# An edge table copied from memory to memory, its two extra columns written as pairs of 8 bytes

## The diff under test

The table's attributes are copied from `edge_attr_128` straight into the first 128 columns of `ea_by_edge`, in ten transfers of up to 5120 rows, all issued on ScalarE's queue without a wait between them. Weight and target are put side by side in an SBUF tile `ends_a` by two activations over all 400 edges of a partition, and written to columns 128 and 129 in four transfers, each of 125 partitions x 100 pairs of 8 bytes. The stage's end waits for all fourteen.

```diff
-        rows_a, ew_a, dst_a = k_.sb("rows_a", [R0, 2, CHUNK, EW]), k_.sb("ew_a", [R0, W0]), k_.sb("dst_a", [R0, W0], I32)
-        a_got, a_put, ends_got, filled = k_.sems("a_got", 2), k_.sems("a_put", 2), k_.sem("ends_got"), k_.sem("filled")
+        ends_a, dst_a = k_.sb("ends_a", [R0, W0, 2]), k_.sb("dst_a", [R0, W0], I32)
+        ew_a = k_.sb("ew_a", [R0, W0])
+        a_put, ends_got, filled = k_.sem("a_put"), k_.sem("ends_got"), k_.sem("filled")
...
-            attributes = w["edge_attr_128"].rearrange("(p t) c -> p t c", p=R0)
-            whole = ea.rearrange("(p t) c -> p t c", p=R0)
-
-            def load(n):
-                act.dma_start(rows_a[:, n % 2, :, 0:C], attributes[:, n * CHUNK:(n + 1) * CHUNK, :]).then_inc(a_got[n % 2], 16)
-
             act.dma_start(ew_a[:, :], w["edge_weight"].rearrange("(p t) -> p t", p=R0)).then_inc(ends_got, 16)
             act.dma_start(dst_a[:, :], w["dst"].rearrange("(p t) -> p t", p=R0)).then_inc(ends_got, 16)
-            load(0)
-            load(1)
+            part = P * CHUNK
+            for at in range(0, w["edge_attr_128"].shape[0], part):
+                n = min(part, w["edge_attr_128"].shape[0] - at)
+                act.dma_start(ea[at:at + n, 0:C], w["edge_attr_128"][at:at + n, :]).then_inc(a_put, 16)
+                puts = at // part + 1
             act.wait_ge(ends_got, 32)
-            for n in range(W0 // CHUNK):
-                s, at = n % 2, slice(n * CHUNK, (n + 1) * CHUNK)
-                act.wait_ge(a_got[s], 16 * (n // 2 + 1))
-                nc.scalar.activation(rows_a[:, s, :, C], ew_a[:, at], ACT.Copy)
-                nc.scalar.activation(rows_a[:, s, :, C + 1], dst_a[:, at], ACT.Copy).then_inc(filled, 1)
-                act.wait_ge(filled, n + 1)
-                act.dma_start(whole[:, at, :], rows_a[:, s, :, :]).then_inc(a_put[s], 16)
-                if n + 2 < W0 // CHUNK:
-                    act.wait_ge(a_put[s], 16 * (n // 2 + 1))
-                    load(n + 2)
-            for s in range(2):
-                act.wait_ge(a_put[s], 16 * (W0 // CHUNK // 2))
+            nc.scalar.activation(ends_a[:, :, 0], ew_a[:, :], ACT.Copy)
+            nc.scalar.activation(ends_a[:, :, 1], dst_a[:, :], ACT.Copy).then_inc(filled, 1)
+            act.wait_ge(filled, 1)
+            for h in range(4):
+                at = slice(h * W0 // 4, (h + 1) * W0 // 4)
+                act.dma_start(ea.rearrange("(p t) c -> p t c", p=R0)[:, at, C:EW], ends_a[:, at, :]).then_inc(a_put, 16)
+            act.wait_ge(a_put, 16 * (puts + 4))
```

## The program it belongs to

```python
h = jnp.maximum(_layernorm(x, axis=-1), 0.0)
x = x + _L0_gnn_ref(h, edge_index, edge_weight, ...)     # edge_weight enters the scores
...
x = x + _L2_gnn_ref(h, edge_index, edge_attr_128, ...)   # edge_attr is summed by source node
    # sums = jax.ops.segment_sum(edge_attr, src, num_segments=n)
...
```

## Where the time went without the edit

| what | value |
|---|---|
| median of 3 runs | 5282.81 us (5282.71 to 5296.06) |
| profiled execution, its own time | 5274.98 us |
| profiled execution, span | 5273.2 us |
| busy, share of the span | PE 64%, VectorE 53%, ScalarE 43%, GpSimd 40% |
| DMA queue q10 (ScalarE's), all stages | 129626 packets, 283.20 MB, 15.4% of 16 engines |
| DMA queue q1 (SyncE's), all stages | 571874 packets, 580.50 MB, 35.7% of 16 engines |
| core 0, 304 to 355 us | no PE, VectorE or GpSimd work, ScalarE 0.81 us, DMA share 0.30, 105 GB/s |

### Profiler output for the unedited kernel

The page is one execution under the profiler, slowest core; times in us unless marked ns, Lnnn a source line. Parts: engine busy times, 40 slices in busy tenths (PEclk is TensorE's granted clock), DMA queues, the critical chain, the costliest instruction groups (busy, mean ns, idle before and its releaser), DMA issues. The chain is left out here.

```text
span 5273.2 us, 94339 instructions
## 1 busy us (share of the span) xinstructions
PE 3389.4 (64%) x17044; PEld 2693.7 (51%) x17045; DVE 2808.1 (53%) x8482; ACT 2285.2 (43%) x5433; POOL 2092.9 (40%) x2221
## 2 busy tenths in 40 slices
PE   0100477666664998766899917767767656676666
PEld 0100233335553787666899905555542235555655
DVE  6920566654444433777555575557765456662222
ACT  0000244445553565666200003358865457774443
POOL 0000477767775333222577704300000012227777
PEclk9999689997676999999655559999999989996666
DMA  2232399998885888777433308756659976665554
GB/s 91 107 116 102 117 294 298 299 284 262 253 256 161 264 284 262 234 237 236 136 108 108 107 19 274 244 167 179 177 148 358 319 221 220 217 208 168 154 152 123
DMA packets 772677, 1049.37 MB, mean 199 GB/s; under 512 B 107078, under 2 KB 594679, under 8 KB 771226
## 3 DMA queue, kind: packets, MB, share of 16 engines
q1 hardware_dynamic: 571874, 580.50, 35.7%
q10 hardware_dynamic: 129626, 283.20, 15.4%
q0 software_dynamic: 70976, 183.89, 12.4%
HBM read 576.22 MB, written 471.02 MB: 199 GB/s over the span
## 5 line engine op out<-in xcount | busy, mean ns | idle before, releaser
L839 ACT ACTIVATE n_hid<-n_x,n_nb,n_rs 128x128 f32<-128x128 f32 x1564 | 655.2, 482 | 369.8 <-DVE n_nb L832 335.2
L812 DVE BATCH_NORM_STATS2 n_st<-n_x 128x6 f32<-128x128 f32 x1564 | 353.7, 282 | 183.6 <-DMA n_x<-in_x_dram 174.4
L791 PE MATMUL l_ps<-l_m,l_hot 128*128 x1568 | 342.5, 394 | 165.3 <-DVEq L777 164.6
L2234 POOL DMA_INDIRECT l_m<-all_P,l_pay x391 | 386.3, 988 | 127.0 <-issue 94.2
L1112 PE MATMUL sc_ps<-sc_q,sc_hot_t 128*128 x1568 | 322.8, 376 | 174.2 <-ACTq L1093 173.9
L954 PE MATMUL n_ps_o<-all_wall,n_hidt 128*128 128x400 f32 (+1 forms) x782 | 328.8, 562 | 154.2 <-DVE n_o L972 153.9
L1480 POOL DMA_INDIRECT gf_f<-all_feat,gf_pay x392 | 376.1, 960 | 126.0 <-issue 119.1
L932 POOL DMA_INDIRECT n_ea<-all_ea_by_edge,n_idx x392 | 372.0, 949 | 133.3 <-issue 119.1
L1053 POOL DMA_INDIRECT sc_kv<-all_kv,sc_pay x392 | 373.2, 952 | 120.0 <-issue 116.0
L791 PEld LDWEIGHTS l_ps<-l_m,l_hot 128*128 128x128 f32 x1568 | 303.5, 291 | 204.8 <-issue 204.1
L1112 PEld LDWEIGHTS sc_ps<-sc_q,sc_hot_t 128*128 128x128 f32 x1568 | 286.4, 268 | 211.1 <-issue 210.6
(11 more groups left out here) (377 smaller groups left out, 7713.6 us busy)
## 6 DMA issues: line engine op xcount, KB each, us to landing
all_kv<-n_o SPq DMA_DIRECT2D x130, 396.0 KB, 3.6
all_sums<-bs_y ACTq DMA_DIRECT2D x98, 514.0 KB, 4.3
n_x<-in_x_dram SPq DMA_DIRECT2D x260, 192.0 KB, 2.5
n_x<-all_x SPq DMA_DIRECT2D x260, 192.0 KB, 2.5
mlp_z<-all_turned SPq DMA_DIRECT2D x260, 192.0 KB, 4.1
all_turned<-mlp_y ACTq DMA_DIRECT2D x260, 192.0 KB, 4.1
sc_q<-all_q SPq DMA_DIRECT2D x98, 272.0 KB, 5.0
all_q<-n_o SPq DMA_DIRECT2D x130, 204.0 KB, 4.2
```

Of the source, the lines that this page charges most:

```text
L791: nc.tensor.matmul(ps[:, bass.ds(node[q], width)], hot[:, h, q, :], flat[:, bass.ds(tile[q], width)], start=False, stop=True, skip_group_c ...
L812: ins = nc.vector.bn_stats(self.st[0:p, h, k, :], x[0:p, k, :])
L839: ins = self.nc.scalar.activation(out[0:s.p, k, :], x[0:s.p, k, :], ACT.Relu, bias=self.nb[0:s.p, s.h, k:k + 1], scale=self.rs[0:s.p, s.h, ...
L2234: pool.indirect_dma_start(m[:, e % RING, :], None, t["P3"], bass.IndirectOffsetOnAxis(ap=pay[:, e:e + 1].bitcast(U32), axis=0)).then_inc(g ...
```

## Timing with the edit

New time over old: 0.9648, so faster.

The changed kernel takes 5100.2 us (5098.44 to 5107.4, 4 runs) against 5286.43 us (5282.71 to 5296.06, 4 runs) for the kernel before beside it: ratio 0.9648, 95% interval 0.9631 to 0.9665, so 186 us less. The profiled execution took 5100.27 us, its span is 5098.5 us.

What follows compares the result with a forecast made beforehand. The table copy on five DMA engines was taken to bound the stage; afterwards the sort would, starting the next stage near 310 us, some 207 us earlier: 5283 - 207 = 5076, rounded to 5080 us, range 5058 to 5275 us.

Steps and rivals of the forecast that it cites:

- What bounded the stage, and why: Edge-table copy, not the sort, ends the stage: DMA share 0.29 read as five engines at their limit, some 21 GB/s each.
- The rows' time: Copy of 25.6 MB of rows, moved once on sixteen engines: 76 us at 16 x 21 GB/s, 152 us at half.
- The pairs' time: 50,000 writes of 8 bytes queued behind the rows, 10,000 on each of five engines at 9 to 20 ns: 90 to 200 us.
- The feared 50 ns per write: Pairs alone take 500 us, stage ends near 630 us, kernel about 5400 us; chance of slower by over 0.3%: 0.18.
- Then the sort bounds the stage: Rows and pairs end near 285 us, the sort ends the stage, and the next starts near 310 us, some 207 us earlier.
- the load that starts it: Sort's start hangs on a load that landed at 57.4 us; this may shift by 10 us either way.
- What follows is unchanged: Stages after this one keep their time, so the kernel gains the 207 us: 5283 - 207 = 5076 us.

## Looking back

### Why the prediction was right, and where a step of it missed

The forecast was 5080 us with a range of 5058 to 5275 us; 5100.2 us was measured.

**What bounded the stage, and why: right.** The prediction read the DMA share of 0.29 as five of sixteen engines, because 125 is five times 25, and said that the table's copy, not the sort, held the next stage back. The main cause of the gain is that the copies now use sixteen engines. With the old SBUF passage kept and only the table laid out on 80 partitions instead of 125 (in five larger chunks), the DMA share of the copy went from 0.29 to 0.95, its rate from 105 to 228 GB/s, and the kernel took 5053.06 us against 5264.43, ratio 0.9604, a larger gain than the change's 0.9648. The larger chunks are not the reason, as within a single load the share went from 0.32 to 1.04 and the rate from 99 to 184 GB/s. With the new memory-to-memory copy cut back into 125 partitions, the kernel took 5213.77 us, ratio 0.990: the rows then ended near 343 us, where the old table was done near 514 us, but the 8-byte pairs behind them lasted until about 460 us. So leaving out SBUF is worth about 1% on five engines, after the pairs have taken their part, and most of the 186 us needs the sixteen. The Trainium skill, in "DMA: Bandwidth & Descriptors", section "Why a DMA increments its semaphore by 16 and not by 1", says that a copy uses the largest number of engines up to 16 that divides the slowest dimension of both sides. By that rule it is 5 for 125 and 16 for 80 or 5120, and the shares agree: 0.29 to 0.33 before (5/16 is 0.31), 0.95 on 80 partitions.

**The rows' time: too short.** For the copy of the 128 attributes of every edge, 25.6 MB in rows, the prediction took 16 times the 21 GB/s of one engine, 76 us, or twice that, 152 us. The rows took 178 us at 147 GB/s in the changed kernel's profile, and moved 164 GB/s on another chip. What failed is the multiplication: with the row copies cut into 125 partitions each of five engines moved about 17 GB/s, and each of sixteen 9 to 10.5. Even the old passage through SBUF, laid out on 80 partitions, reached 228 GB/s and not the 336 of 16 times 21. Copying from memory to memory is not the reason: the same bytes copied once more into a dense table moved at 334 GB/s. The rows into the table go as 512-byte packets to starts 520 bytes apart, and move at half of that; which of the two properties costs it stays open. The Trainium skill, in "DMA: Bandwidth & Descriptors", section "Specifications", gives 512 bytes as the least size for full rate. Here rows of that size, with starts 520 bytes apart, ran at half of the dense copy's rate; the measurement decides.

**The pairs' time: inside its bounds.** The 50,000 writes of 8 bytes were put at 90 to 200 us; they took 122 us. The feared 50 ns per write, which would have made the kernel slower, did not come: 122 us over 10,000 writes per engine is 12.2 ns, if five engines carry them. That their time depends on the layout was shown: on 80 partitions they took 62 us, at a DMA share of 1.79 instead of 0.56, which is 16 to 5.

**"Then the sort bounds the stage": wrong.** Rows and pairs were to end near 285 us, before the sort. They ended at 327 us, because the rows' term was too short, while the sort ended earlier than forecast: the load that starts it landed at 44.1 us instead of 57.4 us, 13 us sooner where up to 10 were allowed for. So the next stage started at 331.3 us and not near 310 us, and that is the 20 us by which the forecast of 5080 us fell short of the measured time. With the pairs on 80 partitions the sort did bound the stage, the next one started at 289.2 us, and the kernel took 5041.13 us against 5264.43, ratio 0.9575. That 5080 us came so close is in part luck. The prediction left 11 us between the sort's last store (298.7 us) and the next stage (310 us) without a row for it; where the sort did bound the stage, 3.1 to 3.2 us were measured. With that and the earlier load the sort would have let the next stage start near 288 us. The forecast was 22 us too late for the path that it named and 21 us too early for the one that held.

**What follows is unchanged: right.** The next stage starts 185.6 us earlier and the medians differ by 186.2 us.

### What to carry to other kernels

When a transfer-bound stage shows a steady DMA share near n/16, with packets of some KB as here, look at the factors of the outermost dimension before redesigning the path: here 80 partitions instead of 125 gave more than the rewrite. Do not multiply the rate by the engines gained: here 3.2 times the engines gave 1.7 to 2.4 times the rate. When two kinds of transfers follow each other on one queue, price each by its packet size, as the DMA view counts them, and add them up before naming what bounds the stage next. A copy into a table with a few extra columns is not priced by the rate of a dense one.

### What the runs showed of the hardware that was not expected

- Sixteen engines were not 3.2 times as fast as five in any of four kinds of transfer. By layout (125 partitions, then 5120 rows or 80 partitions), 512-byte rows into the table moved 87 and then 147 to 168 GB/s, loads of the old passage through SBUF 99 and 184, its whole-row stores 134 and 320, and 50,000 writes of 8 bytes took 122 us and 62 us. The DMA share rose 3.0 to 3.3 times each time (0.37 to 1.11, 0.32 to 1.04, 0.32 to 1.03, 0.57 to 1.79), so the engines were at work and each moved less. What holds them back was not found.
- Another queue's loads got through sooner beside the new row copies. The three loads of the sort, 0.6 MB, landed at 57.4 us beside packets of 3.9 KB (the kernel before) and at 58.3 us beside packets of 2.5 KB (the SBUF passage with 80 partitions), but at 38 to 45 us beside the 512-byte rows, on five engines as on sixteen. Packet size and the target, SBUF or memory, changed together, so the cause is not shown.
- TensorE's granted clock was 0.50 (1.2 GHz) through this stage in the changed kernel's profile and 1.00 (2.4 GHz) before, with only short transposes on the engine in both. It fell at 26 us, after 3.1 us of TensorE work between 20 and 24 us and none since; the kernel before, with 3.2 us there, kept 1.00, and so did the changed kernel on another chip, so the cause stays open. It cost nothing here: from the second of its two first conversions to the start of its last operation the sort took 238.33 us, and 238.35 us before.
